# A fused conv, spectral-mixer and feed-forward kernel: layernorm variances in column tiles, reciprocal deviations spread by DMA

## The edit

The variance product of two or three chunks now goes into one bank: the averaging matrix is 32 columns wide (column b averages image b), and chunk number `at` of its group goes to partitions 32*at to 32*at+31. Ln and Exp then run once for a group, on 64 or 96 partitions, and give rows. The sync engine copies each row by DMA over the 48 channels of its image, into the slot in which the chunk's squares lay; VectorE reads it there. There are five such slots in place of three, five banks for centred chunks in place of four, and one for variances in place of two. The order of the tiles beside both layernorms is new, and the first two idft1 tiles go ahead of mixer_in.

```diff
-LAG = 2
+LN_G = [(0, 1), (2, 3, 4), (5, 6)]
+NG = len(LN_G)
+SV = 5
-BESIDE_LN = [[("t", n) for n in T_LATE[:1]], [("t", n) for n in T_LATE[1:]]] + [[("z", n)] for n in range(NZ)] + [[]]
+P3 = [[("t", 5), ("c", 0), ("c", 1)], [("t", 6), ("c", 2), ("v", 0), ("c", 3)], [("z", 0), ("c", 4), ("v", 1)],
+      [("z", 1), ("c", 5)], [("z", 2), ("c", 6), ("v", 2)], [("z", 3)], [("z", 4)], [("z", 5)]]
+P3_DVE = [("z", 0), ("n", 0), ("n", 1), ("z", 1), ("z", 2), ("n", 2), ("n", 3), ("n", 4), ("z", 3), ("z", 4), ("z", 5),
+          ("n", 5), ("n", 6)]
...
+                def spread(ln, i):
+                    for g, chunks in enumerate(LN_G):
+                        sp.wait_ge(rs_s[ln].sem, rs_s[ln].done(i, g))
+                        for at, n in enumerate(chunks):
+                            for b in range(2):
+                                row = rs[32 * at + b:32 * at + b + 1, g % 2, :]
+                                sp.dma_start(sv[64 * b:64 * b + C, n % SV, :],
+                                             row.unsqueeze(1).to_broadcast([1, C, CH])).then_inc(bc_s[n % SV], 16)
...
+                    if t is not None:
+                        spread("F", t)
                     for k in range(NCH):
...
+                    if f is not None:
+                        spread("A", f)
...
                 def variance(ln, i, n):
-                    pe.wait_ge(sq_s[ln].sem, sq_s[ln].done(i, n))
+                    pe.wait_ge(sq_s[ln].sem, sq_s[ln].done(i, LN_G[n][-1]))
                     free("var" + ln, n)
-                    mm(bank_of["var" + ln, n][:, 0:CH], c("avg"), sq[:, n % (LAG + 1), :]).then_inc(vr_ps[ln].sem, 1)
+                    for at, k in enumerate(LN_G[n]):
+                        ins = mm(bank_of["var" + ln, n][32 * at:32 * at + 32, 0:CH], c("avg"), sv[:, k % SV, :])
+                    ins.then_inc(vr_ps[ln].sem, 1)
...
-                    for n in range(NCH + LAG):
+                    for n in range(NCH + 1):
                         if t is not None and n < NCH:
                             centre("F", t, n, None, xb)
                         if m is not None and n + 1 < X1:
                             dft2(m, n + 1)
-                        if t is not None and n >= LAG:
-                            variance("F", t, n - LAG)
+                        if t is not None and n in (2, 5, 7):
+                            variance("F", t, (2, 5, 7).index(n))
...
+                    if m is not None:
+                        idft1(m, 0)
+                        idft1(m, 1)
                     if f is not None:
                         pe.wait_ge(ln_s["A"].sem, ln_s["A"].done(f))
                         for n in range(len(H_T)):
                             mixer_in(f, n)
-                    if m is not None:
-                        idft1(m, 0)
-                        idft1(m, 1)
...
                 def layernorm(which, i, n):
-                    dve.wait_ge(rs_s[which].sem, rs_s[which].done(i, n))
-                    src, r = bank_of["xc" + which, n][:, 0:CH], ve[:, n % 2, :]
+                    dve.wait_ge(bc_s[n % SV], spread_done(which, i, n))
+                    src, r = bank_of["xc" + which, n][:, 0:CH], sv[:, n % SV, :]
...
-                        if t is not None and n >= LAG:
-                            layernorm("F", t, n - LAG)
+                        for k in {4: (0, 1), 7: (2, 3, 4)}.get(n, ()) if t is not None else ():
+                            layernorm("F", t, k)
                     if t is not None:
                         ffn_hidden(t, 0)
                     for n in range(NCH + 2):
                         if f is not None and n > 2:
                             mlp_out(f, n - 3)
+                        if t is not None and n == 1:
+                            layernorm("F", t, 5)
+                            layernorm("F", t, 6)
```

More of the change, by code:

```diff
@@ L62 @@
 A_D = len(A_T) - 4
-LAG = 2
+LN_G = [(0, 1), (2, 3, 4), (5, 6)]
+LN_OF = {n: (g, c) for g, chunks in enumerate(LN_G) for c, n in enumerate(chunks)}
+NG = len(LN_G)
+SV = 5
 T_LAST = {n: min(2 * n + 1, NX - 1) for n in range(NT)}
@@ L72 @@
 P_COLS = dict(wa1=192, wa2=C, fw1=128 * HB, fw2=128 * HB, a1g=MH, a1b=MH, a1m=MH, a1v=MH, a2g=C, a2v=C)
-C_COLS = dict(cen=128, avg=128, pair=128, ident=128, ones=32, qmask=2, kmask=2, f1=2 * NQ, i1=2 * NJ,
+C_COLS = dict(cen=128, avg=32, pair=128, ident=128, ones=32, qmask=2, kmask=2, f1=2 * NQ, i1=2 * NJ,
               padone=1, lneps=1)
@@ L263, in build @@
         sq_s = {ln: step(f"squares_ready{ln}", NCH, 1) for ln in "AF"}
-        vr_ps = {ln: step(f"variance_product{ln}", NCH, 1) for ln in "AF"}
-        ve_s = {ln: step(f"variance_ready{ln}", NCH, 1) for ln in "AF"}
-        rs_s = {ln: step(f"rstd_ready{ln}", NCH, 1) for ln in "AF"}
+        vr_ps = {ln: step(f"variance_product{ln}", NG, 1) for ln in "AF"}
+        ve_s = {ln: step(f"variance_ready{ln}", NG, 1) for ln in "AF"}
+        rs_s = {ln: step(f"rstd_ready{ln}", NG, 1) for ln in "AF"}
+        bc_s = [sem(f"rstd_spread{e}") for e in range(SV)]
         ln_s = {ln: step(f"layernorm_ready{ln}", NCH, 1) for ln in "AF"}
@@ L731, in build @@
             hid = sb("mlp_hidden", [128, 2, HB, CH], at=part)
-            sq = sb("squares", [128, LAG + 1, CH], at=part)
-            ve = sb("var_rstd", [128, 2, CH], at=part)
+            sv = sb("squares_rstd", [128, SV, CH], at=part)
+            rs = sb("rstd_rows", [96, 2, CH], at=part)
             ln = sb("mixer_tokens", [128, NJ, NA], at=part)
@@ L753, in layernorm_tiles, with last_norm, spread_done @@
             def layernorm_tiles(ln, stream):
-                for n in range(NCH + LAG):
[L755 to L758, removed]
+                for g, chunks in enumerate(LN_G):
+                    for n in chunks:
+                        side.append(("xc" + ln, n, ln_s[ln], n, stream, n % 5))
+                    side.append(("var" + ln, g, ve_s[ln], g, stream, 5))
+            def last_norm(ln, i):
+                if ln == "F":
+                    return ("A", i + 1) if i + 1 < PAIRS else ("F", i - 1)
+                return ("F", i - 2) if i > 1 else ("A", i - 1 if i else None)
+            def spread_done(ln, i, n):
+                lot = max(2 * i - 1, 0) if ln == "A" else min(2 * i + 2, 2 * PAIRS - 1)
+                return 32 * (lot * len(range(n % SV, NCH, SV)) + n // SV + 1)
             side = []
             layernorm_tiles("F", "tail")
-            side += [("fup", j, y16_s, j, "tail", (3, 0, 5)[j]) for j in range(HB)]
+            side += [("fup", j, y16_s, j, "tail", (5, 2, 3)[j]) for j in range(HB)]
             mlp = []
@@ L771, in build @@
                     mlp += [("down", n - 2, x1_s, n - 2, "front")]
-            side += [tile + ((4, 1, 2, 3, 0, 5)[n % 6],) for n, tile in enumerate(mlp)]
+            side += [tile + ((4, 5, 2, 3, 0, 1)[n % 6],) for n, tile in enumerate(mlp)]
             layernorm_tiles("A", "front")
@@ L780, in build @@
                 mid += [("t", n, t_s, n) for n in T_AFTER[m]]
-            for tiles in BESIDE_LN:
-                mid += [(kind, m, t_s if kind == "t" else z_s, m) for kind, m in tiles]
+            for kind, m in [tile for tiles in P3 for tile in tiles if tile[0] in "tz"]:
+                mid += [(kind, m, t_s if kind == "t" else z_s, m)]
             mid = [tile + ("mid", n % 2) for n, tile in enumerate(mid)]
@@ L867, in square, with rstd @@
                     act.wait_ge(xc_ps[ln].sem, xc_ps[ln].done(i, n))
[L868 to L879, removed]
+                    if n >= SV:
+                        act.wait_ge(ln_s[ln].sem, ln_s[ln].done(i, n - SV))
+                    else:
+                        other, rnd = last_norm(ln, i)
+                        if rnd is not None:
+                            act.wait_ge(ln_s[other].sem, ln_s[other].done(rnd))
+                    nc.scalar.activation(sv[:, n % SV, :], bank_of["xc" + ln, n][:, 0:CH], ACT.Square,
+                                         bias=c("padone")).then_inc(sq_s[ln].sem, 1)
+                def rstd(ln, i, g):
+                    rows = slice(0, 32 * len(LN_G[g]))
+                    act.wait_ge(vr_ps[ln].sem, vr_ps[ln].done(i, g))
+                    if g >= 2:
+                        for n in LN_G[g - 2]:
+                            act.wait_ge(bc_s[n % SV], spread_done(ln, i, n))
+                    else:
+                        other, rnd = last_norm(ln, i)
+                        for n in LN_G[NG - 1 - g] if rnd is not None else ():
+                            act.wait_ge(bc_s[n % SV], spread_done(other, rnd, n))
+                    nc.scalar.activation(rs[rows, g % 2, :], bank_of["var" + ln, g][rows, 0:CH], ACT.Ln,
+                                         bias=c("lneps", rows)).then_inc(ve_s[ln].sem, 1)
+                    act.wait_ge(ve_s[ln].sem, ve_s[ln].done(i, g))
+                    nc.scalar.activation(rs[rows, g % 2, :], rs[rows, g % 2, :], ACT.Exp, scale=-0.5)\
                         .then_inc(rs_s[ln].sem, 1)
```

(35 more changed lines are left out.)

## The computation

```python
x = _L0_conv_ref(x, ...)              # batch norms, 7x7 window attention, MLP
t = _to_tokens(x)                     # (32, 3136, 48)
t = t + _L1_attn_ref(_ln_t(t), ...)   # w1, relu, FFT over tokens, complex gate, inverse FFT, w2
t = t + _L1_ffn_ref(_ln_t(t), ...)    # 48 -> 192 -> 48, inputs of the products rounded to fp8 e5m2

def _ln_t(v, eps=1e-05):
    m = jnp.mean(v, axis=-1, keepdims=True)
    s = jnp.var(v, axis=-1, keepdims=True)
    return (v - m) / jnp.sqrt(s + eps)
```

## Baseline

| what | before |
|---|---|
| median time | 3092.44 us |
| profiled execution, time and span | 3092.51 us, 3090.6 us |
| TensorE (PE) busy | 2695.6 us, 87% |
| ScalarE (ACT) busy | 2004.7 us, 65% |
| VectorE (DVE) busy | 1940.6 us, 63% |
| chain of waits, by engine | PE 40%, ACT 15%, DVE 6%, issue 4% |
| load of one xmid_chunk half, 84.0 KB, issue to landing | 2.1 us |
| first and last start of a `squares` activation | 1106.9 and 3062.3 us |

### One profiled run, no edit

One profiled execution on the slowest core, in us unless ns is written; L12 is line 12 of the kernel. 1 busy time (PEld: TensorE's weight loads), 2 busy tenths in 40 slices (PEclk: granted clock), 3 DMA queues, 4 the chain that ended last, 5 costly groups with the idle time before them and its releaser, 6 DMA issues.

```text
span 3090.6 us, 133553 instructions
## 1 busy us (share of the span) xinstructions
PE 2695.6 (87%) x56874; PEld 1873.7 (61%) x56874; DVE 1940.6 (63%) x3440; ACT 2004.7 (65%) x4241; POOL 487.6 (16%) x624
## 2 busy tenths in 40 slices
PE   0199999999999688999899999999999999899986
PEld 0077777777777455664664755646646557466463
DVE  5578888888888633646546556465465564564656
ACT  0077777777777556657657667576586675764764
POOL 4022222222222200001011011010010110100102
PEclk9999999999999799999999999999999999999998
DMA  9722222222222100001001010010010100100001
GB/s 174 153 56 64 64 64 64 64 64 65 65 64 65 46 17 18 15 20 33 9 27 32 3 33 17 18 33 9 27 33 2 34 19 16 33 13 23 22 5 31
DMA packets 146423, 124.80 MB, mean 40 GB/s; under 512 B 106064, under 2 KB 139856, under 8 KB 144336
## 3 DMA queue, kind: packets, MB, share of 16 engines
q1 hardware_dynamic: 137648, 97.95, 13.9%
q0 software_dynamic: 8192, 19.28, 1.9%
q10 hardware_dynamic: 288, 3.24, 0.3%
HBM read 81.86 MB, written 38.54 MB: 39 GB/s over the span
## 4 chain that ended last, share of the span: by engine, by line
PE 40%; ACT 15%; DVE 6%; issue 4%; DVEq 0%; ACTq 0%; POOLq 0%; POOL 0%
PE bank L1003 40%; ACT var_rstd L876 3%; ACT gate_t L895 2%; ACT gate_u L899 2%; ACT gate_t L897 2%; ACT squares L868 2%; ACT gate_u L906 1%; ACT ffn_y L924 1%; DVE ffn_y L1267 1%; ACT mixer_out L916 1%; DVE gate_t L1228 1%; DVE gate_u L1231 1%; DVE ffn_hidden L1270 1%; DVE tokens_front L1259 1%; ACT mlp_hidden L862 1%
## 5 line engine op out<-in xcount | busy, mean ns | idle before, releaser
L843 POOL TENSOR_TENSOR out_chunk<-tokens_tail,ffn_o 128x448 f32<-128x448 f32 x112 | 117.9, 1052 | 1784.7 <-DVE ffn_o L1275 1784.7
L653 DVE TENSOR_REDUCE max<-bank 113x16 f32<-113x784 f32 x256 | 248.1, 969 | 66.1 <-PE bank L567 66.1
L1003 PE MATMUL bank<-xmid_chunk,weights 64*128 64x448 f32 (+1 forms) x672 | 232.0, 604 | 44.3 <-ACT ffn_o L929 17.3
L656 DVE TENSOR_TENSOR shifted<-bank,max 113x784 f32<-113x784 f32 x256 | 249.8, 976 | 32.8 <-DVE max L653 0.2
L489 ACT ACTIVATE probsT<-bank 113x392 f32<-113x392 f32 x512 | 228.3, 506 | 53.9 <-PE bank L583 53.9
L1003 PEld LDWEIGHTS bank<-forward_twiddles,dft 128*96 128x96 f32 x1600 | 196.3, 166 | 108.7 <-issue 57.9
L1226 DVE SCALAR_TENSOR_TENSOR gate_u<-bank,minus_rd,gate_t 96x256 f32<-96x256 f32 (+1 forms) x208 | 97.6, 469 | 251.7 <-ACT gate_u L899 246.0
L1003 PE MATMUL bank<-forward_twiddles,dft 128*96 128x128 f32 x1600 | 218.2, 280 | 24.0 <-DVE gate_t L1228 14.9
L567 PE MATMUL bank<-k,q 64*49 64x98 f32 x8192 | 202.6, 247 | 26.2 <-issue 25.5
L868 ACT ACTIVATE squares<-bank 128x448 f32<-128x448 f32 x224 | 121.4, 542 | 157.5 <-PE bank L1003 157.5
L567 PEld LDWEIGHTS bank<-k,q 64*49 64x49 f32 x8192 | 180.0, 121 | 67.6 <-issue 67.5
(11 more groups left out here) (127 smaller groups left out, 5732.4 us busy)
## 6 DMA issues: line engine op xcount, KB each, us to landing
x_stats_in<-x_dram SPq DMA_DIRECT2D x32, 588.0 KB, 22.8
x_group<-x_dram SPq DMA_DIRECT2D x256, 73.5 KB, 2.5
x_residual<-x_dram SPq DMA_DIRECT2D x256, 73.5 KB, 1.9
x_mid<-x_mid_group POOLq DMA_DIRECT2D x256, 73.5 KB, 2.1
xmid_chunk<-x_mid SPq DMA_DIRECT2D x224, 84.0 KB, 2.1
out_dram<-out_chunk SPq DMA_DIRECT2D x224, 84.0 KB, 1.9
forward_twiddles<-twiddles_dram ACTq DMA_DIRECT2D x1, 1600.0 KB, 6.4
inverse_twiddles<-twiddles_dram ACTq DMA_DIRECT2D x1, 1568.0 KB, 10.3
```

Source lines behind the costliest of these rows:

```text
L653: nc.vector.tensor_reduce(top, src, AX.X, ALU.max).then_inc(mxs.sem, 1)
L656: nc.vector.tensor_tensor(p[PROW, b, :, :, :, 0:WT].rearrange("p r w s t -> p r (w s) t"), src, top.unsqueeze(3).to_broadcast([64 + WT, 2, ...
L843: nc.gpsimd.tensor_tensor(ob[:, k % 2, :], xb[:, tok], o16[:, k % 2, :], ALU.add)\
L1003: return nc.tensor.matmul(dst, lhs, rhs, start=start, stop=stop)
```

## A guess before measuring

ScalarE was taken to bound layernorm F beside the gates, TensorE layernorm A beside idft2. Gains of 2.8 and 1.3 us sum to 4.1 us in each of about 15 full rounds, 62 us: 3030 us, range 2985 to 3085.

## Measured

Change in run time: +28.6%.

The kernel after takes 3980.12 us (median of four executions, 3963.06 to 3992.26), the kernel before 3092.07 us in the same comparison: ratio 1.2864, 95% interval 1.2815 to 1.2913. The change costs 888 us. The kernel before was timed again beside later kernels and took 3096.52 us beside the first four of them and 3098.43 us beside the last two; their ratios are to these.

What follows compares the result with a forecast made beforehand.

Steps and rivals of the forecast that it cites:

- priced it at 2.1 us: Both layernorms: DMA between Exp and VectorE's product estimated at 2.1 us by 84 KB loads, issues about 0.4 us each.
- The strongest way to a slower kernel: Both layernorms: single-partition copies take 5 us or more, TensorE stands; 3 us more a round, near 3135 us; slower 0.13.
- The 2.8 us a round forecast as gain: Layernorm F beside the gates: what is left of 4.5 us after an estimated 1.7 us for held banks.
- 1.7 us were taken off: Layernorm F: first MLP products wait for two banks held by chunks 5 and 6 until rows land; estimated 1.7 us.
- The 4.5 us: Layernorm F beside the gates: what ScalarE and TensorE could both give, before the loss to held banks.
- 4.8 us of ScalarE: Each layernorm: four of seven Ln and Exp pairs go, 4 x (0.63 + 0.58) = 4.8 us of ScalarE.
- 3.7 of TensorE: Each layernorm: four of seven variance passes go if column tiles run at once, 3.7 us of TensorE.
- the first stretch: Layernorm F beside the gates: ScalarE busy 19.81 of 20 us, TensorE 18.21, so ScalarE was taken to bound it.
- second stretch: Layernorm A beside idft2: TensorE busy 17.23 of 18 us, ScalarE 9.90, so TensorE was taken to bound it.
- 1.3 us a round: Layernorm A beside idft2: gain left of 3.7 us, since the end of mixer_in loses its cover of idft1.
- The wait of 2.71 us ahead of mixer_in: Layernorm A beside idft2: this wait was to stay about as long, with idft tiles covering most of the last group's chain.

Runs made afterwards that it cites:

- the early products: Against the kernel with 16 source partitions, the tail layernorm's first two VectorE products moved ahead of the sixth tile's gate sums: 3175.39 us.
- both moves: Against the 16-source-partition kernel, first two VectorE products moved ahead of the sixth tile's gate sums and first MLP chunk behind two dft2 and mixer_out tiles: 3131.85 us.

## Review

### Why the prediction was wrong

The forecast was 3030 us, with 2985 to 3085 as its range; 3980 us were measured, against 3092 before. The direction and the size both missed.

**The main cause: one source partition.** Each copy of a reciprocal deviation reads a single on-chip partition 48 times. The prediction priced it at 2.1 us by loads of the same 84 KB from DRAM, with 0.4 us of issue, and this is the step that failed. In the trace a copy holds the issuing queue for 2.8 us and lands after 10.5 us; where one copy follows another it takes 3.16 us, or 27.2 GB/s (the first three chunks of a layernorm A), and 14 copies belong to each layernorm. With the same copies read from 16 partitions, and nothing else changed, the kernel took 3258 us: 722 of the 888 us. With one row read from DRAM as often, in place of the reciprocal deviations, it took 3247 us, so it isn't the repetition. With four neighbouring source partitions it took 3642 us, with four spread ones 3326 us, so the limit belongs to a neighbourhood of partitions. The Trainium skill, page "SBUF — State Buffer", section "Door 1: The DMA port swizzle", puts one DMA port of 27.2 GB/s on such a neighbourhood; by that, 84 KB take an estimated 3.2 us, and the trace agrees. The destination spread over 48 partitions, as the DRAM loads have it, says nothing about the source.

**The strongest way to a slower kernel was named but far too small.** It was that copies from a single partition take 5 us or more, for 3 us in each round and 3135 us in all. The mechanism was this one: TensorE stands, and runs slow behind it (1.83 us for a centring product of 1.02, and a mean granted clock of 0.69 and 0.71 over the two layernorm stretches, between its levels of 1.2 and 2.4 GHz). The size failed because it was counted as latency, once for each layernorm, where it is a rate: from the first issue of layernorm A to its last product, fourteen copies take 41 us, where TensorE went from its first centring to mixer_in in 22.2 us before. A full round grew by 55 us, not 3 (mean of 14 rounds; 15 had been reckoned with).

**The 2.8 us a round forecast as gain in the stretch with layernorm F did not come, even with quick copies.** With 16 source partitions that stretch took 26.2 us in the mean, 5.5 us longer than before, and the MLP stretch behind it 52.1 us, 4.4 longer. Each had a wait and slow groups behind it. In the first, VectorE's products of the first two chunks stood in its list behind the gate sums of a later tile, so that TensorE's sixth centring waited 4.0 us for its bank; the prediction had no term for this. In the second, the first MLP products waited 2.9 us for the banks of chunks 5 and 6, and six matmul records then took 3.65 us for 1.97. This wait was foreseen and its term too small: 1.7 us were taken off, and moving the first MLP chunk behind other tiles gave back 43.5 us, from 3175 to 3132 us, about 3 us for each round. Moving the two products one place up took the time from 3258 to 3175 us. The 4.5 us from which the 1.7 were taken follow from neither of the prediction's own figures, 4.8 us of ScalarE and 3.7 of TensorE.

**ScalarE was taken as what bounds the first stretch, by its 19.81 busy us of 20.** The forecast gain did not follow from that. With quick copies and the early products, ScalarE had 96 pairs of Ln and Exp in place of 224, was busy for 18.3 us of the stretch in place of 20.4, and the stretch still took 20.8 us in the mean, as before. TensorE's dft2 group there waits for VectorE's gate_t (1.12 us in the trace, 0.51 before): two banks hand the gate tiles from TensorE to ScalarE to VectorE and back, and that loop may keep its pace when ScalarE gets lighter. The latency of the copies, which this kernel has besides, may as well have taken what ScalarE gave back. No run took either away by itself, so the cause stays open.

**In the second stretch the gain was mis-sized.** 1.3 us a round were forecast, from layernorm A to dft1. With quick copies it took 35.3 us in the mean against 35.0 before, with both moves 35.2: no gain. That the four fewer variance passes would run at once was right: three chunks in 0.95 us, where one took 0.92. The wait of 2.71 us ahead of mixer_in, expected to stay, was gone too in a round with quick copies. Other waits came in their place. TensorE waited 0.72 us twice for the last square of a group, 1.38 and 0.80 us for VectorE's copies of idft2 tiles, and 0.69 us behind mixer_in, where the idft1 tiles had stood. The idft1 tiles ran slow: 60 matmul records took 3.43 us where they took 2.00 before, and the mean granted clock of the round's stretch was 0.90, where it had been 1.00. Two rows of the kernel with 16 source partitions, and one of the kernel before:

```profile
2291.98 1.09 PE L1044 MATMUL bank<-constants,mixer_out 128*25 128x64 f32 x64 [1.38 <-DVE idft L1322]
2293.88 3.43 PE L1044 MATMUL bank<-inverse_twiddles,idft 64*48 64x49 f32 x60 [0.80 <-DVE idft L1322]
```

```profile
2095.49 2.00 PE L1003 MATMUL bank<-inverse_twiddles,idft 64*48 64x49 f32 x60
```

The best of these kernels stays 33 us behind the kernel before. Its 14 full rounds account for 24 us of that, 1.7 us a round by the traces. Most lies between layernorm F and the end of the MLP stretch (70.0 us against 68.4), where fp8 products wait up to 1.05 us for their rows and groups behind them run at 1.9 us where 1.0 is usual.

### What to carry to other kernels

Price an on-chip copy by how many partitions it reads as well as by how many it writes; a row that has to be spread should stand on many partitions first, and on more than a few neighbours (3642 us with four neighbours, 3326 with four spread ones), and where a matmul with a 32-column block makes it, 16 copies of it take no more product time than one (0.95 us for a group of two chunks in both kernels). Count copies that follow each other as a rate, not as one latency. When a value comes later than it did, look in the engines' lists for what is queued behind or ahead of its use: here one place in VectorE's list was worth 83 us, from 3258 to 3175.

### What the runs showed of the hardware that was not expected

- Copies of 84 KB, each from a single on-chip partition, ran at 27.2 GB/s where they followed each other, and over the stretch they kept the DMA engines 84% busy while these moved 31 GB/s: a busy share of the DMA engines is not a rate.
- A slow copy is seen first at its issuer: 2.82 us of issue against 0.59. The loads of the next pair queue up behind it: five chunks' loads were issued in 10.9 us, in 5.4 with 16 source partitions, and in 4.5 before.
- ScalarE's square takes 632 ns in the kernel after (141.5 us for 224) and 542 before (121.4 us for 224). It has a bias operand now. That is 0.6 us for each layernorm which the prediction did not count, and it was not tried alone.
- Waits of 4.0 and 2.9 us of TensorE were each followed by groups of nearly double length (1.83 for 1.02 us, 3.65 for 1.97). At the place of the first, a wait of 0.83 us was not, and one of 1.17 us was (1.83 us, in one round of the best kernel).
